# A latent attention layer: merged weights, rotation by a 128-row contraction, grouped value columns, output per unit

### What is the reference?

```python
kv_latent = x @ W_to_kv.T              # W_to_kv 64 x 256
c = kv_latent @ W_compress.T           # W_compress 32 x 64
mu = jnp.mean(c, axis=-1, keepdims=True)
var = jnp.mean((c - mu) ** 2, axis=-1, keepdims=True)
ch = (c - mu) * jax.lax.rsqrt(var + LN_EPS) * ln_gamma + ln_beta
q = ch @ W_q_comp.T
k, v = jnp.split(ch @ W_kv_comp.T, 2, axis=-1)
q = q * cos + _rotate_half(q) * sin
k = k * cos + _rotate_half(k) * sin
scores = jnp.einsum('btd,bsd->bts', q, k) * scale
scores = jnp.where(causal[None], scores, jnp.float32(-1e+30))
attn = jax.nn.softmax(scores, axis=-1)
o = jnp.einsum('bts,bsd->btd', attn, v)
z = o @ W_comp2lat.T
out = z @ W_to_kv + z @ W_out_res.T + b_out_res
```

### What was edited?

`W_to_kv` and `W_compress` are multiplied once into a weight of 256 x 32, and `W_comp2lat` with the sum of the two output weights into one of 32 x 256, repeated for four groups of rows. Queries and keys are each made as 128 rows, four blocks of 32 (plain or rolled weight, times cosine or sine), so that one contraction over 128 rows gives the score. The values are the stationary operand: block `kb` of keys writes rows `32 * (kb % 4)` and up of the result, which comes out turned. Its product with the output weight sums the four groups. The denominator is summed by the Exp instruction, and division, output product and residual are done for each unit. GpSimd adds the output bias beside the norm. The rotation table has 128 rows of 2 x 1024, 1 MB, where it had 32. Removed lines are those of the functions above; the helpers of the loop now stand in the layer, and `turn`, `row_max` and `turned` are as they were.

```diff
+ROT_Q = (0, 1, 0, 1)
+ROT_K = (0, 0, 1, 1)
...
...
+    waves = np.stack([np.concatenate([np.cos(angle).T] * 2), np.concatenate([-sin, sin])]).astype(np.float32)
+    scale = np.float32(1.0) / np.sqrt(np.float32(COMP))
+    return np.stack([np.concatenate([waves[k] * scale for k in ROT_Q]), np.concatenate([waves[k] for k in ROT_K])], axis=1)
...
+        HALF_TILE = P // 2
+        COMP_BANK, MERGE_BANK, V_BANK = 4, 5, 5
+        units = [(b, qt) for b in range(B) for qt in range(TPB)]
+        banks = [(qt + TPC) // TPC for _, qt in units]
+        first = [sum(banks[:u]) for u in range(NT + 1)]
...
             def _(sp):
-                for dst, src in ((w_latT[:, :, :], by_chunk(ins["L3_attn_W_to_kvT"])), (w_lat[:, :], ins["L3_attn_W_to_kv"]),
-                                 (w_res[:, :], ins["L3_attn_W_out_resT"]), (w_comp[:, :], ins["L3_attn_W_compressT"]),
-                                 (w_rot[:, :, :], ins["L3_attn_W_rot"]), (w_v[:, :], ins["L3_attn_W_vT"]),
-                                 (w_back[:, :], ins["L3_attn_W_comp2latT"]),
+                for dst, src in ((w_comp[:, :], ins["L3_attn_W_compressT"]), (w_lat[:, :], ins["L3_attn_W_to_kv"]),
+                                 (w_res[:, :], ins["L3_attn_W_out_resT"]),
+                                 *((w_back[:, j, :], ins["L3_attn_W_comp2lat"]) for j in range(QUAD)),
                                  (gamma[:, :], row(ins["L3_attn_ln_gamma"]).partition_broadcast(P)),
                                  (beta[:, :], row(ins["L3_attn_ln_beta"]).partition_broadcast(P)),
+                                 (w_rot[:, :, :], ins["L3_attn_W_rot"]), (w_v[:, :], ins["L3_attn_W_vT"]),
                                  (b_out[:, :], row(ins["L3_attn_b_out_res"]).partition_broadcast(P)),
-                                 (rope[:, :, :], ins["L3_attn_rope"].rearrange("a d t -> d a t"))):
+                                 (rope[:, :, :], ins["L3_attn_rope"])):
                     sp.dma_start(dst, src).then_inc(w_in, 16)
             @block.gpsimd
             def _(pool):
-                pool.memset(v[:, :, COMP:], 1.0).then_inc(v_ones, 1)
+                pool.wait_ge(w_in, 16 * NLOAD)
+                pool.tensor_tensor(w_both[:, :], w_lat[:, :], w_res[:, :], ALU.add).then_inc(both_ready, 1)
+                for t in range(NT):
+                    pool.wait_ge(n.xn_ready, t + 1)
+                    pool.tensor_tensor(x[:, t, :], x[:, t, :], b_out[:, :], ALU.add).then_inc(b_in_x, 1)
             @block.tensor
             def _(pe):
-                norm_tensor(pe, n)
...
+                pe.wait_ge(both_ready, 1)
+                for c in range(DC):
+                    pe.matmul(ps[:, MERGE_BANK, c * COMP:(c + 1) * COMP], w_lat[:, c * P:(c + 1) * P], w_comp[:, :],
+                              start=c == 0, stop=False, skip_group_check=True)
+                pe.matmul(ps[:, MERGE_BANK, DC * COMP:DC * COMP + D], w_back[:, :, :].rearrange("l j c -> l (j c)"),
+                          w_both[:, :], start=False,
+                          stop=True, skip_group_check=True).then_inc(merge_done, 1)
+                def compressed(g):
+                    pe.wait_ge(n.xnT_ready, g + 1)
+                    if g == 0:
+                        pe.wait_ge(merged, 1)
+                    for t in (2 * g, 2 * g + 1):
+                        for k in range(2):
+                            for c in range(DC):
+                                at = t * P + k * HALF_TILE
+                                mm = pe.matmul(ps[k * HALF_TILE:(k + 1) * HALF_TILE, COMP_BANK, t * COMP:(t + 1) * COMP],
+                                               xnT[:, c, at:at + HALF_TILE], w_in_comp[:, c, :],
+                                               start=t == 0 and c == 0, stop=c == DC - 1, skip_group_check=True)
+                    return mm
+                for g in range(PAIRS):
+                    pe.wait_ge(n.xn_ready, 2 * g + 2)
+                    if g >= 2:
+                        pe.wait_ge(n.xnT_ready, g - 1)
+                    for t in range(2):
+                        for c in range(DC):
+                            at = (t * DC + c) * P
+                            turned = pe.transpose(ps[:, TURN_BANK + g % 2, at:at + P], xn[:, 2 * g + t, c * P:(c + 1) * P],
+                                                  ident[:, :])
+                    turned.then_inc(n.turned, 1)
+                    if g >= 1:
+                        compressed(g - 1)
+                compressed(PAIRS - 1).then_inc(comp_done, 1)
                 pe.wait_ge(comp_ready, 1)
...
-                pe.wait_ge(compT_ready, NCH)
                 for ch in range(NCH):
-                    for r in range(4):
...
+                    pe.wait_ge(compT_ready, ch + 1 if ch >= 2 else NCH)
+                    for r in range(2):
+                        i = 2 * ch + r
+                        if i >= 4:
+                            pe.wait_ge(rot_ready, i - 3)
+                        pe.matmul(ps[:, i % 4, :], w_rot[:, r, :], compT[:, ch * CH:(ch + 1) * CH], start=True,
+                                  stop=True).then_inc(rot_done, 1)
                 for t in range(NT):
-                    mm = pe.matmul(ps[:, COMP_BANK, t * COMP:(t + 1) * COMP], compT[:, t * P:(t + 1) * P], w_v[:, :],
-                                   start=True, stop=True)
+                    for k in range(2):
+                        at = t * P + k * HALF_TILE
+                        mm = pe.matmul(ps[k * HALF_TILE:(k + 1) * HALF_TILE, V_BANK, t * COMP:(t + 1) * COMP],
+                                       compT[:, at:at + HALF_TILE], w_v[:, :], start=t == 0, stop=t == NT - 1,
+                                       skip_group_check=True)
                 mm.then_inc(v_done, 1)
                 pe.wait_ge(rot_ready, 2 * NCH)
+                def scores(u):
+                    b, qt = units[u]
+                    if u >= 2:
+                        pe.wait_ge(exp_ready, u - 1)
+                    for c0 in range(0, (qt + 1) * P, CH):
+                        w = min(CH, (qt + 1) * P - c0)
+                        bank = S_BANK + 2 * (u % 2) + c0 // CH
+                        pe.matmul(ps[:, bank, 0:w], qT[:, u * P:(u + 1) * P], kT[:, b * S + c0:b * S + c0 + w], start=True,
+                                  stop=c0 + w < (qt + 1) * P)
+                    pe.matmul(ps[:, bank, w - P:w], core.identb[:, :], core.cmask[:, :], start=False,
+                              stop=True).then_inc(s_done, 1)
...
+                def weigh(u):
+                    b, qt = units[u]
+                    pe.wait_ge(turn_ready, first[u + 1])
+                    if u >= 2:
+                        pe.wait_ge(res_ready, u - 1)
+                    for kb in range(qt + 1):
+                        j = kb % QUAD
+                        mm = pe.matmul(ps[32 * j:32 * j + COMP, O_BANK + u % 2, 0:P], v[:, b * TPB + kb, :],
+                                       probT[:, u % 2, kb * P:(kb + 1) * P], start=kb < QUAD, stop=kb + QUAD > qt,
+                                       skip_group_check=True)
+                    mm.then_inc(pv_done, 1)
+                def project(u):
+                    pe.wait_ge(oT_ready, u + 1)
+                    rows = COMP * min(units[u][1] + 1, QUAD)
+                    pe.matmul(ps[:, O_BANK + u % 2, P:P + D], oT[0:rows, u % 2, :], w_out[0:rows, :], start=True,
+                              stop=True).then_inc(out_done, 1)
+                scores(0)
                 pe.wait_ge(v_ready, 1)
-                pe.wait_ge(v_ones, 1)
...
+                pe.wait_ge(merged, 2)
+                for u in range(NT):
+                    if u + 1 < NT:
+                        scores(u + 1)
+                    turn(u)
+                    if u >= 2:
+                        project(u - 2)
+                    if u >= 1:
+                        weigh(u - 1)
+                project(NT - 2)
+                weigh(NT - 1)
+                project(NT - 1)
...
             def _(act):
+                act.wait_ge(merge_done, 1)
+                act.activation(w_in_comp[:, :, :], ps[:, MERGE_BANK, 0:DC * COMP].rearrange("p (c k) -> p c k", c=DC),
+                               ACT.Copy).then_inc(merged, 1)
+                act.activation(w_out[:, :], ps[:, MERGE_BANK, DC * COMP:DC * COMP + D],
+                               ACT.Copy).then_inc(merged, 1)
                 norm_scalar(act, n)
-                for ch in range(NCH):
-                    act.wait_ge(lat_done, ch + 1)
-                    act.activation(latT[:, ch * CH:(ch + 1) * CH], ps[0:LATENT, ch, :], ACT.Copy).then_inc(lat_ready, 1)
                 act.wait_ge(var_ready, 1)
-                act.activation(std[:, :], sums[:, :], ACT.Sqrt, bias=eps[:, 0:1], scale=1.0 / COMP).then_inc(std_ready, 1)
+                act.activation(std[:, :], sums[:, :], ACT.Sqrt, bias=core.eps[:, 0:1], scale=1.0 / COMP).then_inc(std_ready, 1)
...
```

(131 more changed lines are left out.)

74 lines of the change are left out of this document (15 added, 59 removed).

### Where does the old version spend its time?

One profiled execution on the slowest core, in us unless ns is written; L12 is line 12 of the kernel. 1 busy time (PEld: TensorE's weight loads), 2 busy tenths in 40 slices (PEclk: granted clock), 3 DMA queues, 4 the chain that ended last, 5 costly groups with the idle time before them and its releaser, 6 DMA issues. The chain is left out here.

```text
span 2515.2 us, 38183 instructions
## 1 busy us (share of the span) xinstructions
PE 1902.5 (76%) x14235; PEld 1333.9 (53%) x14235; DVE 1336.4 (53%) x3492; ACT 649.3 (26%) x1192; POOL 727.4 (29%) x1009
## 2 busy tenths in 40 slices
PE   4699999888992466646977888888757979965653
PEld 2344444566771156543666577777534636644442
DVE  4477666421224699994323577777774042254222
ACT  2155565222221433321102011110212112214220
POOL 4211111040005066631310344544200000017884
PEclk9799999888996799987988755555578975567997
DMA  3701110163212022210005200000000000064856
GB/s 104 149 3 52 23 30 2 60 230 128 66 58 70 27 80 71 76 51 0 1 21 108 44 2 2 2 2 2 1 6 30 1 11 0 1 190 118 192 95 153
DMA packets 113169, 142.17 MB, mean 57 GB/s; under 512 B 36663, under 2 KB 93532, under 8 KB 112988
## 3 DMA queue, kind: packets, MB, share of 16 engines
q1 hardware_dynamic: 95452, 110.36, 15.7%
q0 software_dynamic: 15360, 27.28, 5.3%
q10 hardware_dynamic: 2176, 2.10, 0.3%
HBM read 96.66 MB, written 43.02 MB: 56 GB/s over the span
## 5 line engine op out<-in xcount | busy, mean ns | idle before, releaser
L708 DVE TENSOR_REDUCE a_negmax<-ps 128x1 f32<-128x512 f32 (+3 forms) x384 | 207.4, 555 | 82.8 <-PE ps L539 37.6
L1359 POOL TENSOR_TENSOR s_drive<-s_size,s_b_wide 128x1024 f32<-128x1024 f32 x64 | 150.6, 2354 | 139.1 <-DVE s_h L1514 71.8
L674 ACT ACTIVATE a_prob<-ps 128x1024 f32<-128x1024 f32 (+1 forms) x192 | 155.4, 811 | 109.7 <-PE ps L569 71.3
L1414 PE MATMUL ps<-ident,s_part 128*128 128x128 f32 x1024 | 129.2, 280 | 65.8 <-DVE s_part L1522 65.8
L1414 PEld LDWEIGHTS ps<-ident,s_part 128*128 128x128 f32 x1024 | 123.1, 194 | 76.1 <-DVE s_part L1522 71.6
L97 PE MATMUL ps<-ident,xn 128*128 128x128 f32 x256 | 53.2, 377 | 128.8 <-DVE xn L84 127.3
L1514 DVE TENSOR_TENSOR_SCAN s_h<-ps,s_drive 128x1024 f32<-128x1024 f32 x64 | 146.5, 2290 | 2.6 <-POOL s_drive L1359 2.6
L536 PE MATMUL ps<-a_k_stack,a_q_stack 96*128 96x512 bf16 (+3 forms) x384 | 130.9, 344 | 4.6 <-DVE a_negmax L708 2.8
L1558 PE MATMUL ps<-xnT,f_w1T 128*128 128x512 f32 x256 | 115.6, 612 | 11.6 <-DVE f_w2T L2545 7.6
L1569 PE MATMUL ps<-f_w2T,f_hT 128*128 128x256 f32 x512 | 116.6, 386 | 5.2 <-DVE f_hT L1751 5.2
L2110 PE MATMUL ps<-t_g,t_k_tok 128*64 128x8 f32 x1024 | 65.8, 255 | 69.2 <-DVE t_g L2404 69.2
(11 more groups left out here) (466 smaller groups left out, 4272.7 us busy)
## 6 DMA issues: line engine op xcount, KB each, us to landing
s_b_wide<-s_b_rows SPq DMA_DIRECT2D x32, 512.0 KB, 3.7
m_w_gu<-L_ffn_gate_up SPq DMA_DIRECT2D x64, 192.0 KB, 3.4
a_parts<-a_part SPq DMA_DIRECT2D x48, 128.0 KB, 2.0
a_q_stack<-a_parts SPq DMA_DIRECT2D x96, 64.0 KB, 2.9
a_k_stack<-a_parts SPq DMA_DIRECT2D x96, 64.0 KB, 3.0
m_w_d<-L_ffn_down SPq DMA_DIRECT2D x64, 96.0 KB, 3.8
m_w<-L_ffn_w13T SPq DMA_DIRECT2D x2, 2728.0 KB
m_xe_rows<-m_zeros SPq DMA_DIRECT2D x13, 384.0 KB, 6.0
```

Source lines behind the costliest of these rows:

```text
L674: act.activation(prob[:, s % 2, i % 2 * 2:i % 2 * 2 + 2, q0:CH], ps[:, bank:bank + 2, q0:CH], ACT.Exp).then_inc(exp_ready, 1)
L708: dve.tensor_reduce(negmax[:, g % 2, r, h, i:i + 1], ps[:, PIECE_BANK + every % 2, 0:w], AX.X, ALU.max, negate=True).then_inc(max_ready, 1)
L1359: pool.tensor_tensor(drive[:, s % 2, :], dtx[:, c, span(i)], b_wide[:, i % WIDE, :], ALU.mult).then_inc(drive_ready, 1)
L1414: mm = pe.matmul(y_at(t, s % DC), part[:, s % 2, t * P:(t + 1) * P], ident[:, :], start=False, stop=s % PER_B >= PER_B - DC, skip_group_ch ...
```

### How long did it take before?

| what | value |
|---|---|
| median of 3 runs | 2518.86 us |
| profiled execution, its own time | 2516.97 us |
| its span | 2515.2 us |
| mean granted TensorE clock | 0.801 |
| TensorE busy | 1902.5 us (76%) |
| VectorE busy | 1336.4 us (53%) |
| ScalarE busy | 649.3 us (26%) |
| GpSimd busy | 727.4 us (29%) |
| second attention, first to last instruction | 2021.68 to 2215.14 us |
| its attention loop | about 2093 to 2176 us |
| first attention, values (L582) | stationary 128 rows x 17 columns, moving 128x256, x1536 |

### What was expected?

It took the attention loop as bound by TensorE at clock 0.50. Loop, turns and outputs would fall from 122 us to about 55 (47 at 1.00 plus waits and tail), nothing net ahead: 67 us gained, 2452 us, range 2438 to 2486.

### Did it help?

Run time went down by 3.1%.

The changed kernel takes 2438.55 us, the median of 4 runs (2435.73 to 2441.6), against 2518.99 us (2513.8 to 2519.7) for the kernel before: ratio 0.9689, 95% interval 0.9672 to 0.9705, so 80.4 us less. (The ratio is estimated over the single runs; the quotient of the two medians is 0.9681.) Its profiled execution took 2435.73 us with a span of 2433.5 us, mean granted clock 0.818.

A forecast was written before the change was run, and what follows sets the result against it.

The forecast's parts named there:

- The main step: Attention loop: with 128-row scores, values and output products the clock reaches 1.00 soon after its start; 94 us at 0.50 become 47.
- the price of the values: Attention loop: value products are 9,216 columns, 31 us at clock 0.50, and gain nothing by themselves (27.8 us before).
- The loop with its outputs: Loop, turns and output products: 122 us before, about 55 after, including small units' waits and the tail; 67 us gained.
- The products that make the values: Ahead of the loop: these products grow by 1 or 2 us.
- The rotations: Ahead of the loop: they halve from 27.5 to 13.7 us, still 32 rows at clock 0.50.
- The early wait: Norm's square root waits for merged weights and every load, moving from 2028.14 to about 2038 us: 10 us lost.
- GpSimd's bias additions: Beside the norm, ahead of the loop: they may cost a few more us.
- the loop would start about where it did: Ahead of the loop: halved rotations against the later square root, grown values and bias additions, net about no change.
- two rival times: Whole kernel: 2488 us if only the clock stays low, 2525 us in the strongest way to slower; slower had chance 0.02.
- the slowest case: Whole kernel: clock stays 0.50, norm held up 20 us, 16 units add about 2 us each: 2525 us; slower 0.02.

### Why was the prediction right, and which of its terms were mis-sized?

The prediction was 2452 us, range 2438 to 2486; 2438.55 us was measured, at the lower edge. It forecast 67 us of gain and 80.4 came.

**The main step held.** It said that the old attention loop was bound by TensorE at the lower clock, 1.2 GHz, because of products that contract over 32 or 64 rows, and that with 128-row scores, values and output products the clock would reach 2.4 GHz soon after the loop's start. In the new kernel the granted clock is 0.50 for the first 7 us of the loop and 1.00 after that. The cause was tested apart from all else: the kernel before, with its 32 rows of queries and keys padded to 128 by zeros, took 2478.3 us, 39.9 us less, and its loop ran at 1.00 but for its first 3 us, some 3 us in the middle and its last 4. That is half of the outcome, and the largest single cause. Of the three kinds of product that the prediction named, only the scores had 32 rows inside the old loop; its values contracted over 128 rows already, at 0.50.

The 128 rows of the scores are not the only support of the new clock. With the scores of the new kernel cut to 32 rows, which leaves out three of the four terms of each score, it took 2449.99 us, and the clock still rose, 28 us into the loop. With the value products also put into one column group (32 columns of TensorE's array, where the new kernel uses four such groups in turn), and the output product over 32 rows with them, it took 2481.29 us, and the clock stood at 0.50 for all but 15 or 16 us of 97. The prediction took the three kinds of product together and did not say that the scores alone are nearly enough. Whether the grouped values or the wide output product are the second support was not tested.

The Trainium skill says on its page "TensorE: Matmul & The Clock Gate", Part 1, that the gate is set "based on how busy the PE has been recently". The loop of before was busy 78.78 of 79.00 us and stood at 0.50, so here the measurement decides: busy time as the profile counts it was not enough, and rows, even of zeros, made the difference.

**The step that failed was the price of the values**, the products of the attention weights with the values. The prediction said that "the values gain nothing by themselves", and put their 9,216 columns at 31 us at the lower clock, 15.5 at the full one. They were busy 31.5 us in the old kernel (the 27.8 us that the prediction gives leave out 17 of 144 instructions) and 8.6 us in the new one. The prediction took products in different column groups of the array as one stream; they run side by side. With all of them in one group, and the output product over 32 rows, the values were busy 19.0 us and the kernel took 2451.89 us, 13.3 us more. By the Trainium skill's page "TensorEngine Tiling (Array Packing)", section Tiling Modes, a stationary operand of 128 rows by 32 columns leaves room for four independent tiles; the trace agrees that they overlap, at 19.0/8.6 = 2.2 times.

The loop with its outputs took 50.3 us (2082.07 to 2132.36) where 55 were forecast, and two misses hide in that. The overlap gives 10.2 us that were not forecast. Without it the loop would have had some 60 us, 5 more than forecast, so the other terms were too cheap together. That they partly cancel is luck.

**What made up the outcome.** From the moment when ScalarE copies the values, just ahead of the loop, to the next layer, the old kernel took 123.6 us and the new one 51.1. With zeros under the old scores this was 85.1 us, so the clock is worth 38.5 us, 35 of them in the loop itself. The overlap of the column groups is worth 10.2. The 24 us that are left were not tested apart: the old kernel stood 39.6 us behind its loop, turning the results and multiplying them with two output weights at 0.50, and the new one has one output product for each tile of 128 queries inside the loop, 10.2 us busy, mostly at 1.00. As these pieces come from different kernels, their split is approximate. The stretch ahead of the loop gave 6.7 us more.

**The same error sat in the stretch ahead of the loop.** The products that make the values there were to grow by 1 or 2 us; cut into two halves of 64 columns they fell from 7.0 to 3.6 us. That the two halves overlap like the groups is argued from this time alone. The rotations were sized well: 27.4 us became 14.0, at 0.50 as forecast.

**The early wait was seen, and a little too cheap.** The square root of the norm was to come 10 us later, because the merged weights wait for all 13 loads; it came 12.1 us later, 18.6 us into the layer instead of 6.5. With the merge waiting for its own seven loads only, the kernel took 2425.65 us, 12.9 us less: 7.8 us of that is the earlier square root, and 3.2 us lie between it and the values, most of them from a spell at the full clock about the start of the rotations, which the wait does not explain. GpSimd's bias additions did slow VectorE's normalisation, 11.01 us instead of 5.25 for the 16 tiles; with the merge waiting for its own loads the tiles ahead of the additions took 409 ns each and those beside them 895. But TensorE was the slower one there, at 0.50 until 2055 us, so by what the trace shows the additions set nothing; this was not tried apart.

The forecast that the loop would start about where it did (71.5 us into the layer) was thus off by 7.5 us, since it started after 64.0; that and the 5 us of the loop are 12 of the 13 us by which the gain was undersized.

One of the prediction's two rival times does not follow from its own terms. For the slowest case they are 28 us less in the loop at the lower clock, 13.7 less for the rotations, 1 to 2 more for the values, 20 for the norm and 32 for waits of 2 us at each of the 16 tiles of queries, which makes 2531 us and not 2525. Nothing else hung on it.

### What carries over to other kernels?

Where TensorE is busy without a pause at a granted clock of 0.50, look at how many rows its products contract over before counting instructions: padding the scores from 32 to 128 rows with zeros gave 39.9 us here. Price products in different column groups as overlapping, not as a sum. And when a small product is moved to the head of a layer, let it wait for its own loads: one semaphore for all loads tied it to a 1 MB table that it does not read, and held the norm up by 7.8 us; the kernel without this wait took 12.9 us less.

### What did the runs show of the hardware?

- Rows of zeros raise the granted clock like rows of data: 0.50 to 1.00 in the loop of before, its scores padded from 32 to 128 rows, and 0.50 to 1.00 again in its output products, padded from 64 to 128 rows.
- 128 rows are not enough alone. The new norm and compression stretch turns 128 x 128 tiles and multiplies 128 rows by 64 stationary columns; TensorE is busy 8.92 of 9.00 us between 2046 and 2055 us and stays at 0.50. The old values contracted over 128 rows too, in a loop at 0.50. The turns of the old norm, without products between them, came to 0.84 on average between 2033 and 2037 us:

```profile
2033.00:2037.00 4.00, 2.97 (x18) 2.02 (x17) 1.03 (x4) 2.96 (x6) 0.00 (x0) 0.84 0.00 0
```

- Additions of 128 x 256 on GpSimd beside a normalisation of the same size on VectorE slow it: 409 ns for a tile alone, 895 ns beside them.
- The clock's course differs between nearly identical programs and runs: 2.5 us less in the rotations once the square root came earlier, and one run in four 16 us shorter, at a mean clock of 0.813 instead of 0.807, with 32-row scores and one column group.
